# Start transfers, first normalisation, left tap and turns in a two-stream transformer kernel

## The chip, the cores and the metric

The program runs on all 8 NeuronCores of one Trainium2 chip. Each core takes 4 of the 32 sequences, alone: there is no exchange between cores. The metric is the device time in microseconds of the slowest core; the profiled execution is one such run, with its span from the first to the last instruction. TensorE makes matrix products and transposes into PSUM, VectorE (DVE), ScalarE (ACT) and GpSimd (POOL) compute element by element, SyncE (SP) only issues transfers here.

## The reference

```python
x = x + xattn0(layernorm(x), ctx)      # 16 heads of 16, 77 context tokens, D = 256
x = x + ffn0(layernorm(x))
x = x + xattn1(layernorm(x), ctx)
x = x + moe(layernorm(x))              # 16 experts, 4 of them per token, and a shared one

def ffn0(x):
    h = bit_linear(x, w1)              # rounds x per row to 8 bits, w1 to -1, 0, 1; 256 -> 1024
    h = conv1d(h, conv_w, width 3) + conv_b    # depthwise along the 256 positions, zero padded
    return bit_linear(silu(h), w2)     # 1024 -> 256
```

All tensors are float32; x is 32 x 256 x 256, ctx is 32 x 77 x 256.

## The kernel before

A core's 1024 tokens are cut into two streams of 512 tokens (two sequences each), numbered 0 and 1. Each stream has its own SBUF tiles and four PSUM banks A to D of 128 x 512. Both run the same list of steps (`front_steps`, then the experts): layer normalisation `ln`, keys, masked keys `kblk`, values `vals`, transposes `xT`, query product `q`, then per tile of 128 tokens the scores `sc` in three chunks of heads, transposes `pt` of the probabilities and products `av` with the values, then `oT` and `wo`; after it the feed-forward block (`quant`, `xsT`, `ffh` for eight blocks m of 128 hidden channels, magnitudes, `q2`, `w2`), the second attention, the gate, and 17 experts (`h1`, `h3`, `u`, `y`). Weights are shared by the streams, the six operands of each expert's product are split in a high and a low part.

Every engine runs one queue in order. On each, a step is a piece of a generator per stream, and the table `TURNS` says by a string of 0 and 1 which stream's piece comes next; this sets the whole order by hand. Semaphores carry the dependencies: `bank_full` and `bank_free` of each bank, `x_in`, `att_in` for loads, `xn_ready`, `taps_ready`, `conv_ready` and so on. A piece whose semaphore isn't there holds everything behind it on its engine.

*Start.* SyncE and ScalarE issue all loads at once, in the order of lines 427 to 439 and 755 to 760: rows of x (`xin`), context (`ctxT`), the four weights `att_w` of the first attention (number 0 query, 1 key, 2 value, 3 output), masks and biases. VectorE takes the statistics of the rows (line 945), then negated mean and variance (955, 956); GpSimd makes `rstd` with a power (1271) and `shift` (1273); ScalarE normalises into `xn` (829), issues the 2 MB of feed-forward weights `raw_w` behind that (770), and TensorE transposes `xn` (509). TensorE's products for keys are line 530, values 541, queries 573, scores 592, values' weighting 619. `kblk` is line 1299. The values go to DRAM and come back in another layout (SyncE 411 to 417). VectorE sums the absolute feed-forward weights (978).

*Left and right tap.* In `ffh` each block's bank (A for even m, B for odd) is read four times: ScalarE writes the centre tap with bias to `hid` (792) and the left tap to a tile of its own (796), VectorE adds the right tap (962) and frees the bank, GpSimd adds the left tap's tile (1328), ScalarE applies silu (800), TensorE transposes (683) and VectorE reduces the magnitudes (970). Behind the eighth block VectorE makes the scales (1171 to 1181) and runs `q2` (1190, 1201).

## Time and profile before

| | |
|---|---|
| median of 3 runs | 372.36 us (369.37 to 388.42) |
| profiled execution, its own time | 369.66 us |
| its span on the slowest core | 366.8 us |
| spans of the 8 cores | 364.8 to 366.8 us |
| mean granted TensorE clock of the cores | 0.980 to 0.991 |
| TensorE busy in the span | 333.1 us (91%) |
| VectorE busy | 226.1 us (62%) |
| ScalarE busy | 182.8 us (50%) |
| GpSimd busy | 179.5 us (49%) |

Busy shares are means over stages that are limited by different engines. A row of a timeline has the start in us, the duration, the engine and line, what is written from what, and in brackets how long the engine had been idle and who released it. In a group of instructions the two numbers behind the bar are the sum in us and the mean in ns. A granted clock of 1.00 is 2.4 GHz, 0.50 is 1.2 GHz. The chain that ended last is found by going back from the last instruction to what released it each time.

### The profile page before, as it was taken

The page shows a single profiled execution, that of the slowest core. Times are in us where ns is not written, and L with a number is a line of the kernel's source. Part 1 is how long each engine was busy: PE and PEld are TensorE (multiplying, and loading weights), DVE is VectorE, ACT ScalarE, POOL GpSimd, SP SyncE. Part 2 cuts the span into 40 slices and gives each one's busy share as a digit, 9 for nine tenths or more (in the row PEclk, how much of TensorE's full clock was granted, in tenths as well). Part 3 has the DMA queues.
Part 4 walks back from the last instruction along what each step waited for, and adds up shares of the span by engine and source line. Part 5 has one row for each costly group of instructions (what it writes and reads, how often), then busy time and mean ns, then how long its engine had stood idle before and what let it go on. Part 6 is the DMA issues. An engine that isn't in the chain of part 4 may idle for free.

```text
span 366.8 us, 5296 instructions; the slowest of 8 cores (364.8 to 366.8 us)
## 1 busy us (share of the span) xinstructions
PE 333.1 (91%) x1924; PEld 268.4 (73%) x1924; DVE 226.1 (62%) x485; ACT 182.8 (50%) x312; POOL 179.5 (49%) x138
## 2 busy tenths in 40 slices
PE   1899999998778658999999989999999999999995
PEld 1555889886446443576889857889888898888885
DVE  3356987676798999686867574554363424425323
ACT  1464445265968624375574654544454434525440
POOL 0379079312445439049100111776786686676591
PEclk9999999999989995999999999999999999999999
DMA  7957000000275000000013003472475452894003
GB/s 193 319 59 164 5 3 0 2 0 2 21 161 146 0 2 0 2 20 25 2 43 130 2 0 97 116 211 86 110 222 159 132 160 65 249 238 76 2 0 114
DMA packets 33444, 30.58 MB, mean 83 GB/s; under 512 B 22354, under 2 KB 25452, under 8 KB 33420
## 3 DMA queue, kind: packets, MB, share of 16 engines
q1 hardware_dynamic: 31620, 27.32, 28.5%
q10 hardware_dynamic: 1800, 2.94, 2.8%
q8 instruction: 15, 0.25, 0.3%
q14 instruction: 9, 0.07, 0.1%
HBM read 28.51 MB, written 1.74 MB: 82 GB/s over the span
## 4 chain that ended last, share of the span: by engine, by line
PE 72%; DVE 15%; ACT 7%; DMA 2%; issue 1%; POOL 1%; ACTq 1%; DVEq 0%; POOLq 0%
PE bank_B L732 12%; PE bank_A L732 12%; PE bank_D L619 7%; PE bank_D L746 7%; PE bank_C L746 7%; PE bank_A L592 4%; PE bank_B L592 4%; PE bank_C L605 4%; PE bank_D L573 2%; PE bank_B L645 2%; DMA att_w<-in_att_w 2%; ACT xn L829 2%; PE bank_C L573 2%; PE bank_D L541 2%; DVE arena L962 2%; DVE am_block L970 2%
## 5 line engine op out<-in xcount | busy, mean ns | idle before, releaser
L1337 POOL TENSOR_TENSOR arena<-arena 128x512 f32<-128x512 f32 x32 | 47.9, 1502 | 26.1 <-ACT arena L910 16.9
L1225 DVE TENSOR_TENSOR w_lo<-raw_w,w_hi 128x768 fp32r<-128x768 f32 x34 | 40.9, 1209 | 31.9 <-ACT w_hi L890 31.8
L1343 POOL TENSOR_TENSOR u_lo<-arena,u_hi 128x512 fp32r<-128x512 f32 x34 | 45.7, 1348 | 26.2 <-ACT u_hi L919 26.2
L1249 DVE TENSOR_TENSOR arena<-arena,bank_B 128x512 f32<-128x512 f32 x34 | 23.1, 686 | 49.5 <-POOL arena L1337 39.4
L1271 POOL TENSOR_TENSOR rstd<-var_eps,neg_half 128x4 f32<-128x4 f32 x8 | 8.1, 1014 | 92.4 <-DVE var_eps L956 92.4
L919 ACT ACTIVATE u_hi<-arena 128x512 fp32r<-128x512 f32 x34 | 21.3, 632 | 60.9 <-DVE arena L1249 58.7
L766 ACT ACTIVATE arena<-bank_C 128x512 f32<-128x512 f32 (+2 forms) x50 | 25.8, 528 | 48.4 <-PE bank_C L605 43.7
L619 PEld LDWEIGHTS bank_D<-vals,arena 128*128 128x128 f32 (+1 forms) x320 | 38.8, 192 | 2.2 <-issue 1.9
L619 PE MATMUL bank_D<-vals,arena 128*128 128x51 f32 (+3 forms) x320 | 39.1, 269 | 0.0
L1328 POOL TENSOR_TENSOR arena<-arena 128x510 f32<-128x510 f32 x16 | 20.7, 1298 | 20.8 <-DVE arena L962 20.8
L890 ACT ACTIVATE w_hi<-raw_w 128x768 fp32r<-128x768 f32 x34 | 28.1, 838 | 2.3 <-PE bank_D L746 2.2
L732 PE MATMUL bank_A<-xmT_hi,w_hi 128*128 128x512 f32 x68 | 27.2, 400 | 0.3 <-ACT arena L910 0.3
L732 PE MATMUL bank_A<-xmT_hi,w_lo 128*128 128x512 f32 x68 | 26.7, 392 | 0.0
L732 PE MATMUL bank_B<-xmT_hi,w_hi 128*128 128x512 f32 x68 | 26.6, 391 | 0.0
L732 PE MATMUL bank_B<-xmT_hi,w_lo 128*128 128x512 f32 x68 | 26.5, 390 | 0.0
L732 PE MATMUL bank_A<-xmT_lo,w_hi 128*128 128x512 f32 x68 | 26.5, 390 | 0.0
L732 PE MATMUL bank_B<-xmT_lo,w_hi 128*128 128x512 f32 x68 | 26.5, 389 | 0.0
L910 ACT ACTIVATE arena<-bank_A 128x512 f32<-128x512 f32 x34 | 19.7, 590 | 12.0 <-PE bank_A L732 12.0
L605 PEld LDWEIGHTS bank_C<-ident,arena 128*128 128x128 f32 (+1 forms) x160 | 19.2, 142 | 8.3 <-ACT arena L766 2.1
L605 PE MATMUL bank_C<-ident,arena 128*128 128x128 f32 (+1 forms) x160 | 25.0, 276 | 0.1
L783 ACT ACTIVATE arena<-arena 128x924 f32<-128x924 f32 (+1 forms) x32 | 21.4, 713 | 1.8 <-DVE arena L1098 1.7
L592 PE MATMUL bank_A<-arena 128*128 128x308 f32 (+2 forms) x64 | 20.8, 435 | 1.6 <-ACT arena L766 1.6
(172 smaller groups left out, 831.7 us busy)
## 6 DMA issues: line engine op xcount, KB each, us to landing
raw_w<-in_moe_w SPq DMA_DIRECT2D x34, 384.0 KB, 4.3
arena<-comb_rows SPq DMA_DIRECT2D x16, 512.0 KB, 6.4
raw_w<-in_ff_w ACTq DMA_DIRECT2D x4, 512.0 KB, 6.9
att_w<-in_att_w SPq DMA_DIRECT2D x6, 256.0 KB, 5.4
xin<-in_x SPq DMA_DIRECT2D x4, 256.0 KB, 7.0
out<-xr SPq DMA_DIRECT2D x4, 256.0 KB, 2.3
v_rows_scratch<-v_keys SPq DMA_DIRECT2D x4, 154.0 KB
v_rows<-v_rows_scratch SPq DMA_DIRECT2D x8, 72.0 KB, 3.0
```

Source lines behind the costliest of these rows:

```text
L592: mm = nc.tensor.matmul(bank[b][:, (lo - h0) * CTX:(hi - h0) * CTX], st.qT[:, o, t * P:(t + 1) * P], st.kblk[:, seq, o, lo - 8 * o:hi - 8 ...
L605: mm = nc.tensor.transpose(bank["C"][0:n, j * P:(j + 1) * P], st.prob[:, t % 2, r:r + n], ident[:])
L619: mm = nc.tensor.matmul(bank["D"][:, lo * VW:(hi + 1) * VW], st.probT[0:n, i, :], st.vals[0:n, t // (T // NB), c, 0:hi - lo + 1, :].rearra ...
L732: mm = nc.tensor.matmul(bank[b][:], w[:, k, :], x[:, k, :], start=j == 0, stop=j == 3 * KD - 1)
L746: mm = nc.tensor.matmul(st.yb[t // 2][:, t % 2 * D:(t % 2 + 1) * D], u[:, n % 2, t * P:(t + 1) * P], st.w2(w, n), start=n == 0 and j == 0 ...
L766: return nc.scalar.activation(out, src, func, **kw).then_inc(st.bank_free[b], 1)
L783: nc.scalar.activation(part, part, ACT.Exp, scale=HD ** -0.5).then_inc(st.p_ready, 1)
L890: nc.scalar.activation(st.w_hi[:, n % SPLIT_SLOTS, :], st.raw[:, n % RAW_SLOTS, :], ACT.Copy).then_inc(st.hi_ready, 1)
L1225: nc.vector.tensor_tensor(st.w_lo[:, n % SPLIT_SLOTS, :], st.raw[:, n % RAW_SLOTS, :], st.w_hi[:, n % SPLIT_SLOTS, :].bitcast(F32), ALU.su ...
L1249: nc.vector.tensor_tensor(st.m_t[:, n % 2, :], st.m_silu[:, n % 2, :], bank["B"][:], ALU.mult).then_inc(bank_free["B"], 1)
L1337: nc.gpsimd.tensor_tensor(st.m_silu[:, n % 2, :], st.m_silu[:, n % 2, :], st.comb_b[:, c % 2, j, :], ALU.mult).then_inc(st.u_ready, 1)
L1343: nc.gpsimd.tensor_tensor(st.u_lo[:, n % 2, :], st.m_t[:, n % 2, :], st.u_hi[:, n % 2, :].bitcast(F32), ALU.subtract).then_inc(st.ulo_read ...
```

## The change

Transfers: SyncE issues the first stream's rows and the head mask, waits for the first half of those rows (`x_in[0]`), issues value and query weights, waits for the key weights (`att_in[0, 1]`), and issues the second stream's context and rows. The row mask goes to ScalarE's queue. Output bias and weights, the 2 MB of feed-forward weights and the tap weights move behind the second stream's value rows on SyncE.

Start of TensorE: 28 matmuls of `ones` by `ones` (128 columns) into the second stream's bank B. The steps read `keys`, `ln`, `kblk`, `xT`, `vals`, `q` in the first layer. First `ln`: VectorE writes `xn` as (x - mean) * rstd; no negated mean, no `shift`. `kblk` yields between its two sequences. The query product writes bank C, then D; scores of chunk 0 wait for C alone, those of chunk 1 for D.

Left tap: for even m as before (its tile is used by every second block). For odd m ScalarE writes only the centre, and VectorE adds the left tap from the bank, then the right; silu waits for VectorE instead of GpSimd.

`TURNS` is new for all five engines; below its first line for VectorE.

```diff
-    steps = [("ln", 0), ("keys", 0), ("kblk", 0), ("vals", 0), ("xT", 0), ("q", 0)]
+    steps = [("keys", 0), ("ln", 0), ("kblk", 0), ("xT", 0), ("vals", 0), ("q", 0)]
-    "dve": "0001101100000000011110101100000001100001100000100000001101011011001011001000111000101110000000100101"
+    "dve": "0000011111000011111101000100000110000000001000001111000000010110010001111000001110000111100000001011"
@@ value_rows, SyncE
+                if l == 0 and st is streams[-1]:
+                    sp.dma_start(att_brow[:, 0, 1], dram["att_brow"][:, 0, 1]).then_inc(bo_in[0], 16)
+                    sp.dma_start(att_w[:, 0, 3], dram["att_w"][:, 0, 3]).then_inc(att_in[0, 3], 16)
+                    for i in range(FF_PIECES):
+                        sp.dma_start(raw_ff[i], dram["ff_w1" if i < FF_PIECES // 2 else "ff_w2"][:, ff_columns(i)]).then_inc(ff_in[i], 16)
+                    for name, tile in (("conv_w", conv_w), ("conv_b", conv_b)):
+                        sp.dma_start(tile[:], dram[name]).then_inc(conv_in, 16)
@@ SyncE, start
-            sp.dma_start(att_w[:, 0, 0], dram["att_w"][:, 0, 0]).then_inc(att_in[0, 0], 16)
             sp.dma_start(headmask[:], dram["headmask"]).then_inc(headmask_in, 16)
+            sp.wait_ge(streams[0].x_in[0], 16)
+            for i in (2, 0):
+                sp.dma_start(att_w[:, 0, i], dram["att_w"][:, 0, i]).then_inc(att_in[0, i], 16)
+            sp.dma_start(att_brow[0:CTX, 0, 0], dram["att_brow"][0:CTX, 0, 0]).then_inc(bv_in[0], 16)
+            sp.wait_ge(att_in[0, 1], 16)
@@ TensorE
+            pe.wait_ge(dve_setup, 1)
+            for _ in range(WARMUP):
+                nc.tensor.matmul(streams[-1].bank["B"][:, 0:P], ones[:], ones[:], start=True, stop=True)
-                        for o, b in enumerate("DC"):
+                        for o, b in enumerate("CD"):
-                        if t == 0 and c == 0:
-
-                            both_read(st, "CD", ("q", l))
+                        if t == 0 and c < 2:
+
+                            both_read(st, "CD"[c], ("q", l))
@@ ScalarE, conv_taps and ff_silu
+                if m % 2:
+                    centre.then_inc(st.taps_ready, 1)
+                    return
-                act.wait_ge(st.conv_ready, m + 1)
+                if m % 2:
+                    act.wait_ge(st.bank_free["B"], st.emptied("B", ("ffh", m)))
+                else:
+                    act.wait_ge(st.conv_ready, m // 2 + 1)
@@ VectorE, conv_right becomes conv_outer
+                if m % 2:
+                    st.links.mark(nc.vector.scalar_tensor_tensor(out=h[:, :, 1:S], in0=psum[:, :, 0:S - 1], scalar=conv_w[:, m, 0:1],
+                                                                 in1=h[:, :, 1:S], op0=ALU.mult, op1=ALU.add))
+                    yield
+                    st.links.wait()
@@ VectorE, ln
+                        if s == ("ln", 0):
+                            yield
+                            dve.wait_ge(st.rstd_ready, 1)
+                            for t in range(T):
+                                nc.vector.tensor_scalar(st.xn[:, t, :], st.xin[:, t, :], st.mv[:, t, 0:1], st.rstd[:, t:t + 1],
+                                                        ALU.subtract, ALU.mult).then_inc(st.xn_ready, 1)
```

The order on TensorE at the start, before; names end in the stream's number, line 509 transposes (eight per stream, two shown), 530 are keys, 541 values, 573 queries, 592 scores:

```order
L530 MATMUL bank_C0<-ctxT0,att_w 128x154 x4
L541 MATMUL bank_D0<-att_w,ctxT0 77x256 x4
L509 MATMUL bank_A0<-ident,xn0 128x128
L509 MATMUL bank_B0<-ident,xn0 128x128
...
L530 MATMUL bank_C1<-ctxT1,att_w 128x154 x4
L573 MATMUL bank_D0<-arena0,att_w 128x512 x2
L573 MATMUL bank_C0<-arena0,att_w 128x512 x2
L541 MATMUL bank_D1<-att_w,ctxT1 77x256 x4
L592 MATMUL bank_A0<-arena0 128x462
L592 MATMUL bank_B0<-arena0 128x154
```

And after the change (528 are the added matmuls, 543 keys, 518 transposes, 554 values, 586 queries, 605 scores):

```order
L528 MATMUL bank_B1<-ones 128x128 x28
L543 MATMUL bank_C0<-ctxT0,att_w 128x154 x4
L518 MATMUL bank_A0<-ident,xn0 128x128
L518 MATMUL bank_B0<-ident,xn0 128x128
...
L554 MATMUL bank_D0<-att_w,ctxT0 77x256 x4
L586 MATMUL bank_C0<-arena0,att_w 128x512 x2
L586 MATMUL bank_D0<-arena0,att_w 128x512 x2
L543 MATMUL bank_C1<-ctxT1,att_w 128x154 x4
...
L554 MATMUL bank_D1<-att_w,ctxT1 77x256 x4
L605 MATMUL bank_A0<-arena0 128x462
```

The first stream's value product went from ahead of its transposes to behind them; the second stream's keys, from ahead of the query product to behind it; its value product stays ahead of the first scores, and its transposes have come ahead of them too.

The order on VectorE in the feed-forward block, from the first stream's scales on, before (962 right tap, 970 magnitudes, 1190 and 1201 the two passes of `q2`):

```order
L1181 TENSOR_SCALAR inv20<-inv20 128x4
L962 SCALAR_TENSOR_TENSOR arena1<-bank_A1,conv_w,arena1 128x2x255
L970 TENSOR_REDUCE am_block1<-bank_C1 128x4
L1190 TENSOR_TENSOR arena0<-arena0,bank_D0 128x512 x2
L1201 TENSOR_SCALAR arena0<-arena0 128x512
L1190 TENSOR_TENSOR arena0<-arena0,bank_D0 128x512
L1201 TENSOR_SCALAR arena0<-arena0 128x512
L962 SCALAR_TENSOR_TENSOR arena1<-bank_B1,conv_w,arena1 128x2x255
L1190 TENSOR_TENSOR arena0<-arena0,bank_D0 128x512
L970 TENSOR_REDUCE am_block1<-bank_D1 128x4
L962 SCALAR_TENSOR_TENSOR arena1<-bank_A1,conv_w,arena1 128x2x255
L1201 TENSOR_SCALAR arena0<-arena0 128x512
```

And after it (971 left tap, 975 right tap, 982 magnitudes, 1208 and 1219 the passes of `q2`):

```order
L971 SCALAR_TENSOR_TENSOR arena1<-bank_B1,conv_w,arena1 128x2x255
...
L1199 TENSOR_SCALAR inv20<-inv20 128x4
L975 SCALAR_TENSOR_TENSOR arena1<-bank_B1,conv_w,arena1 128x2x255
L975 SCALAR_TENSOR_TENSOR arena1<-bank_A1,conv_w,arena1 128x2x255
L1208 TENSOR_TENSOR arena0<-arena0,bank_D0 128x512
L982 TENSOR_REDUCE am_block1<-bank_C1 128x4
L1208 TENSOR_TENSOR arena0<-arena0,bank_D0 128x512
L1219 TENSOR_SCALAR arena0<-arena0 128x512
L1208 TENSOR_TENSOR arena0<-arena0,bank_D0 128x512
L971 SCALAR_TENSOR_TENSOR arena1<-bank_B1,conv_w,arena1 128x2x255
L1219 TENSOR_SCALAR arena0<-arena0 128x512
```

Block 1 of the second stream (bank B1), whose right tap stood ahead of the scales, stands among them with both taps, and block 3's left tap (971) is among the passes of `q2`.

The order on SyncE, before, from its first transfer to the second stream's value rows:

```order
L427 DMA xin0<-in_x 128x2x256 x2
L431 DMA att_w<-in_att_w 128x512
L432 DMA headmask<-in_headmask 128x8
L434 DMA ctxT1<-in_ctxT 128x2x154
L427 DMA xin1<-in_x 128x2x256 x2
L437 DMA rowmask<-in_rowmask 128x40
L438 DMA att_brow<-in_att_brow 128x256
L439 DMA att_w<-in_att_w 128x512
L411 DMA v_rows_scratch<-v_keys0 77x32x16
L411 DMA v_rows_scratch<-v_keys1 77x32x16
L416 DMA v_rows0<-v_rows_scratch 128x9x16 x2
```

And after, to the feed-forward weights:

```order
L435 DMA xin0<-in_x 128x2x256 x2
L439 DMA headmask<-in_headmask 128x8
L442 DMA att_w<-in_att_w 128x512 x2
L443 DMA att_brow<-in_att_brow 77x256
L446 DMA ctxT1<-in_ctxT 128x2x154
L435 DMA xin1<-in_x 128x2x256 x2
L412 DMA v_rows_scratch<-v_keys0 77x32x16
L417 DMA v_rows0<-v_rows_scratch 128x9x16 x2
...
L412 DMA v_rows_scratch<-v_keys1 77x32x16
L417 DMA v_rows1<-v_rows_scratch 128x9x16 x2
...
L421 DMA att_w<-in_att_w 128x512
L423 DMA raw_w<-in_ff_w1 128x1024 x2
```

The loads of 431, 438 and 439 left their places; what stood on ScalarE's queue at 770 is at 423 here, behind both streams' values.

## Rows read from the trace of the kernel before

**Rows 1.** Busy time by stretch; brackets of the span: us from A to B, length, engines, PEclk, DMA
```profile
0.00:7.40 7.40, 0.00 (x0) 0.00 (x0) 1.96 (x11) 1.49 (x2) 0.19 (x4) 1.00 0.73 183
7.40:15.00 7.60, 5.98 (x17) 4.20 (x18) 3.10 (x18) 2.75 (x6) 1.21 (x2) 1.00 0.98 290
...
35.00:80.00 45.00, 44.90 (x318) 38.99 (x317) 35.81 (x80) 23.65 (x45) 21.00 (x13) 1.00 0.04 13
...
90.00:116.00 26.00, 19.68 (x94) 13.41 (x94) 20.82 (x37) 22.27 (x38) 13.63 (x12) 0.93 0.53 108
116.00:137.00 21.00, 14.20 (x89) 10.02 (x88) 20.64 (x53) 11.00 (x18) 8.14 (x7) 1.00 0.03 10
137.00:150.00 13.00, 10.41 (x26) 4.85 (x26) 10.03 (x15) 4.54 (x8) 8.86 (x8) 0.61 0.00 0
150.00:206.00 56.00, 55.89 (x371) 45.24 (x370) 42.88 (x96) 33.15 (x58) 14.48 (x10) 1.00 0.11 36
...
220.00:362.80 142.80, 142.37 (x818) 124.41 (x818) 62.67 (x91) 62.32 (x100) 92.70 (x66) 1.00 0.46 126
```

**Rows 2.** Timeline of the start: start us, us, engine, line, operation [idle before it]
```profile
7.17 0.75 DVE L945 BATCH_NORM_STATS2 stats<-xin 128x6 f32<-128x256 f32 x2 [1.41 <-DMA xin<-in_x]
...
7.46 2.39 PE L530 MATMUL bank_C<-ctxT,att_w 128*128 128x154 f32 x8 [7.46 <-DMA att_w<-in_att_w]
...
8.76 1.01 POOL L1271 TENSOR_TENSOR rstd<-var_eps,neg_half 128x4 f32<-128x4 f32 x1 [8.33 <-DVE var_eps L956]
...
10.17 0.60 ACT L829 ACTIVATE xn<-xin,shift,rstd 128x256 f32<-128x256 f32 x1 [3.75 <-POOL shift L1273]
...
11.41 3.65 PE L541 MATMUL bank_D<-att_w,ctxT 128*77 128x256 f32 x8 [1.56 <-DMA att_w<-in_att_w]
...
17.05 1.96 PE L573 MATMUL bank_D<-arena,att_w 128*128 128x512 f32 x4
...
20.56 1.89 PE L541 MATMUL bank_D<-att_w,ctxT 128*77 128x256 f32 x8
...
22.29 0.94 PE L592 MATMUL bank_A<-arena 128*128 128x462 f32 x2
```

**Rows 3.** The same timeline, from the second stream's scores to the full stretch
```profile
31.10 1.04 PE L592 MATMUL bank_A<-arena 128*128 128x462 f32 x2 [0.78 <-ACT arena L766]
...
35.84 1.00 PE L619 MATMUL bank_D<-vals,arena 128*128 128x51 f32 x8
...
40.28 0.25 DVE L1106 RECIPROCAL rsum<-bank_D 128x16 f32<-128x16 f32 x1
```

**Rows 4.** Groups of instructions by line and shape, 86 to 138 us
```profile
L1328 POOL TENSOR_TENSOR arena<-arena 128x510 f32<-128x510 f32 x16 | 20.7, 1298 | 20.8 <-DVE arena L962 20.8
...
L962 DVE SCALAR_TENSOR_TENSOR arena<-bank_B,conv_w,arena 128x510 f32<-128x510 f32 x8 | 5.9, 742 | 1.8 <-ACT arena L796 1.8
...
L796 ACT ACTIVATE arena<-bank_B,conv_w 128x510 f32<-128x510 f32 x8 | 5.4, 681 | 0.0
```

**Rows 5.** Chain that ended last, in order of time, 86 to 165: start us, us, what
```profile
115.65 0.20 DVE am L1171
...
129.15 0.66 DVE arena L962
...
136.75 1.02 POOL rstd L1271
```

**Rows 6.** Timeline, the two streams' first roundings of the activations
```profile
80.10 1.14 DVE L1145 TENSOR_SCALAR xn<-xn,inv 128x256 f32<-128x256 f32 x4
...
98.86 2.16 DVE L1145 TENSOR_SCALAR xn<-xn,inv 128x256 f32<-128x256 f32 x4
```

**Rows 7.** The same chain, second layer's query product of the first stream
```profile
141.91 3.75 PE bank_D L573 x4
...
148.65 0.70 ACT arena L766
```

**Rows 8.** Transfers issued in the first 60 us: count, size, us to landing
```profile
raw_w<-in_ff_w ACTq DMA_DIRECT2D x4, 512.0 KB, 6.9
```

More of the change, by code:

```diff
@@ L44 @@
 LAG = 2
+WARMUP = 28
 CHUNK = 2
@@ L818, in program @@
                         a.then_inc(st.bank_free["C"], 1)
-                    elif what in ("ln", "lnf", "mln"):
+                    elif what in ("ln", "lnf", "mln") and s != ("ln", 0):
                         yield
                         ln = LN_INDEX[s]
-                        src = st.xin if s == ("ln", 0) else st.xr
-                        if s == ("ln", 0):
-                            for half in range(2):
-                                act.wait_ge(st.x_in[half], 16)
-                        act.wait_ge(st.rstd_ready, 2 * (ln + 1))
+                        act.wait_ge(st.rstd_ready, 2 * ln + 1)
                         for t in range(T):
-                            nc.scalar.activation(st.xn[:, t, :], src[:, t, :], ACT.Identity, bias=st.shift[:, t:t + 1],
+                            nc.scalar.activation(st.xn[:, t, :], st.xr[:, t, :], ACT.Identity, bias=st.shift[:, t:t + 1],
                                                  scale=st.rstd[:, t:t + 1]).then_inc(st.xn_ready, 1)
-                        if s == ("ln", 0) and st is streams[0]:
-                            load_ffn()
                     elif what == "oT":
```

81 lines of the change are left out of this document (38 added, 43 removed).

## The prediction

> **What bounds the kernel now.** I read the stretches first, to see which engine is full where. TensorE is full from 35 to 80 us (44.90 of 45.00), from 150 to 206 (55.89 of 56.00) and from 220 to 362.8, the seventeen experts of both streams (142.37 of 142.80) [rows 1]. In those stretches another order of turns can't make its products shorter, it can only open gaps. What can be won lies between them, where TensorE waits: the first 7.4 us (nothing), 7.4 to 15 (5.98 of 7.60), and 90 to 150, the feed-forward block, with 19.68 of 26.00, 14.20 of 21.00 and 10.41 of 13.00 [rows 1]. In the feed-forward stretches the reader should look at the other columns: from 90 to 116 ScalarE has 22.27 of 26 and VectorE 20.82, from 116 to 137 VectorE alone is full (20.64 of 21), and from 137 to 150 the granted clock is 0.61, a mean over the two levels, so much of it at 1.2 GHz [rows 1].
>
> Then the start in order of time. The last first-stream rows land at 7.17, GpSimd raises the variances to the power at 8.76, ScalarE normalises from 10.17, but TensorE, which takes its work in order, has the value product ahead of the transposes; it starts at 11.41, when its weights land, and runs to 15.06 at the lower clock (3.65 us; the second stream's same product takes 1.89) [rows 2]. So the query product stands at 17.05 and the first scores at 22.29 [rows 2]; the second stream's first scores at 31.10, after a wait of 0.78 for the read-out of the query bank, and the first product with the values at 35.84 [rows 3]. From there on TensorE is full.
>
> **The change, part by part.**
>
> *The start.* Removed or moved: ahead of the first x rows and key weights nothing else competes now; value and query weights are asked for when the first half of the rows is there, the second stream's rows when the key weights are there, the feed-forward weights (2 MB) only behind the second stream's value rows on SyncE. Added: 28 matmuls of 128 columns on ones. VectorE normalises instead of ScalarE, from mean and rstd, so shift and negated mean drop out. The value product goes behind the transposes.
>
> Cost of the 28: the products of 256 columns took 1.89 us for four at the full clock, thus 0.24 per 128 columns, and 3.65 for four at the lower, 0.46 [rows 2]. That makes 6.6 us at best and 12.8 at worst from about 1.0 on: they end between 7.6 and 13.8. Before, 2.39 + 3.65 = 6.04 us of products ran low before the clock rose [rows 2], with a pause between. Unbroken work should do no worse; I take the end at 9.5, in the lower half of the bounds. Behind it, all at the full clock: keys 1.2 (half of 2.39) to 10.7; eight transposes 0.8 (between 15.06 and 17.05 lie they and one key product, 1.99 less 1.2) to 11.5. The rows should be normalised by then: 183 GB/s over 7.4 us are 1.35 MB [rows 1], while rows, context, key weights and identity are 0.99 MB now, so they are in at about 6; then the same 2.6 us to the end of the power, then four operations of VectorE of 0.28 (1.14 for four [rows 6]), about 10. Values 1.9 to 13.4, query two banks of 1.75 (1.96 is one with its tail) to 16.9, second stream's keys 1.0, transposes 0.8, values 1.9: first scores at 20.6, 1.7 earlier than before. Then scores 1.8 and the second query product 3.5: second stream's first scores at 25.9, 5.2 earlier than 31.10. TensorE and VectorE serve both streams, so the stretch that is full from 35 us is brought forward by about the mean, 3.4; some of it will be lost where VectorE starts its full stretch (its first reciprocal was at 40.28 [rows 3]). I take **-3.0**. Bounds: -5.2 if all of the second stream's lead counts, 0 if the 28 run low to the end (then keys end at 15, scores of the second stream about 30).
>
> The value loads, reads of x and the weights of the feed-forward each wait behind one another on SyncE now. Behind its wait for the key weights stand the second stream's context and rows; they land at about 10 by the 4 to 5 us that such a load needs here, and the second stream's statistics aren't due before the first stream's value read-out at about 13.5. Behind its wait for the second stream's value rows (about 21.5) stand the output weights and the 2 MB. They are issued at about 25 to 27.5; with the 6.9 us to landing of before [rows 8] the last is there at 34.5. The four sums over them stand in VectorE's order among the scores; the first comes after some eleven score chunks, about 31. Hidden, with little to spare for the first: **0**, and up to +3 if the small value packets slow it.
>
> *Query banks in the order C, D, and scores that wait only for the bank of their heads.* The read-out of the second bank (0.70 at 148.65 [rows 7]) then lies beside the first scores. In the first layer it is in the start's count (the 0.78 at 31.10); in the second layer it is **-0.7** for the first stream, 0 if the clock or another wait hides it.
>
> *The left tap.* For blocks 1, 3, 5, 7 of each stream ScalarE loses a pass of 0.68 and GpSimd an addition of 1.30, VectorE gains a pass like L962, 0.74 alone and 0.66 back to back [rows 4, 5]. In the chain of an odd block (bank, centre, left, right, silu, transposes, magnitude) this is 0.7 + 1.3 - 0.7 = 1.3 us less. In sum VectorE has 8 x 0.66 = 5.3 us more. Up to the first stream's last magnitudes (90 to 116) VectorE had 5.2 us idle and ScalarE was the fullest, so the four lefts (2.6) fit, and the shorter chain and four tap passes less (4 x 0.6 on ScalarE) bring the reduction of the magnitudes, at 115.65 before [rows 5], forward; going through the new order of both engines row by row with these durations I get about 1.8 us. Behind it VectorE was full for 21 us until GpSimd's power at 136.75 [rows 5]. There now stand the second stream's four lefts and the right tap of its block 1, which was ahead before: 5 x 0.66 = 3.3 us more, with nothing to hide it. Sum -1.8 + 3.3 = **+1.5**. Bounds: +5.3, if the first part gives nothing back, and -1.8, if the second part's idle on TensorE and the drop of the clock behind it swallow the extra.
>
> How VectorE's plain passes stand beside GpSimd bears on this. Four roundings took 1.14 us with GpSimd idle and 2.16 while it added a tap [rows 6]. The Trainium skill, "SBUF — State Buffer", section "Who interferes with whom", says that a VectorE tensor-scalar operation in its two-port mode and a GpSimd instruction exclude each other, and that whichever comes second waits for all of the other; a VectorE operation with one SBUF input outside that mode is not touched. By that rule the left tap, which reads PSUM and one SBUF operand, is free of it, and each addition that goes takes a lock away. By the rule the sum would be about 1.5 lower, 365.9; by the rows alone, where I saw roundings beside one addition only, I leave it out. It is rival B.
>
> *The rest of the turns.* In the full stretches I set 0: they are full before [rows 1] and the products are the same. In the last 4 us the order of the streams is exchanged, with the same two additions and stores.
>
> **The sum:** -3.0 - 0.7 + 1.5 = -2.2. The profiled execution took 369.66 us (span 366.8, 2.9 around it), below the median of 372.36; so 369.66 - 2.2 = 367.4.
>
> **The rivals.**
> A, the forecast, 0.50: 364 to 370.
> B, the locks and the clock, 0.20: the second pass of roundings costs 2.16 - 1.14 = 1.0 more beside one addition [rows 6], the second step of the quantisation at most as much; with half the additions gone I count 1.5 back. If TensorE's wait at 137 gets shorter too, the query product there, 3.75 us for one bank against 1.96 [rows 2, 7], is again at 2.4 GHz, 1.8 for a bank and 3.5 for both. Time: 367.4 - 1.5 = 365.9 without the clock, 362.4 with it. For it: the 13 us at 0.61 [rows 1] follow TensorE's wait for the statistics. Against: the chain from the last statistics over GpSimd and ScalarE to the transposes is not shortened by anything.
> C, slower, 0.15: VectorE becomes the bound for all of the feed-forward block, the lefts cost their full 5.3. Place: from the first left pass to the first stream's variances. -3.0 - 0.7 + 5.3 = +1.6, 371.3. It decides against the change once the block loses more than 3.7. For it: 20.82 of 26 and 20.64 of 21 [rows 1] with 5.3 to be added to 5.5 idle. Against: ScalarE had 22.27 of the first 26 and is relieved.
> D, the start does not move, 0.12: the 28 matmuls run low throughout or the rows land no sooner. 0 - 0.7 + 1.5 = +0.8, 370.5.
> E, the late 2 MB hold VectorE, 0.03: +3 on the forecast, 370.4, or more where it meets C.
>
> **How the numbers follow.** The likeliest is 367.4. 362.5 is B with the clock; 372 holds C with some lateness. Beyond them about 1 in 10 each at most. A measurement of this kernel tells 2%, 7.4 us, from no change: below 362.3 lie half of B and a start at its bound, 0.12; above 377 C with D and E together, 0.05; within 0.83.
>
> **What would show it.** Right: the first transposes before 12 us, at the granted clock 1.00 and their half of the duration; first scores near 20.6 and 25.9; full TensorE from about 32; VectorE full from the reduction of the magnitudes to the variances, that stretch near 24 us instead of 21; the four sums without a wait for a load; the expert stretch still 142.8. Wrong: the 28 still running after 12; VectorE with gaps in the feed-forward block; new gaps of TensorE in 35 to 80, 150 to 206 or among the experts; a wait of a sum for raw_w.

## The result, and the profile after

The changed kernel took 382.07 us (median of 6 runs, 376.11 to 416.65) against 370.05 for the kernel before in the same runs; the forecast was 367.4. Every ratio here and below, against the kernel before and with its 95% interval, leaves out the runs in which the cores of a die ran at a lower clock, and also any run more than 1.5% above the fastest of its kernel. For the change, three runs are left (376.11, 377.35, 380.44): slower by a ratio of 1.0205, interval 1.0145 to 1.0264. The second rule has a price here: the profiled execution, 383.71, in which a single core was late, is not in the ratio. With it the mean of four is 379.4, against 370.4 for the five such runs of before, 2.4%. So a ratio of a kernel in which single cores fall late understates its loss.

The first thing to see is the span of each core. Before, the eight lay between 364.8 and 366.8 us. After, in the profiled execution:

```profile
core 0: 365.1 us, clock 0.981
core 1: 369.4 us, clock 0.975
...
core 4: 369.4 us, clock 0.975
core 5: 381.9 us, clock 0.951
core 6: 363.4 us, clock 0.995
core 7: 367.8 us, clock 0.986
```

Core 6 is faster than any core of before and core 5 is 15 us slower; the time of the kernel is that of the last core. Which core is last changes from run to run (in the run of 380.44 it was core 0, with 378.6, and core 5 had 365.1). So the question is not what the change costs, but what makes a core fall out. The two cores of this one execution, the best and the worst, are read side by side.

The stretches of core 6 (columns as in [rows 1], whose rows these answer; the one from 42 to 66 is new):

```profile
7.40:15.00 7.60, 7.60 (x47) 5.87 (x46) 4.21 (x18) 1.75 (x4) 3.40 (x3) 1.00 0.53 156
35.00:80.00 45.00, 44.05 (x316) 38.70 (x315) 37.84 (x82) 21.64 (x42) 22.76 (x13) 1.00 0.19 56
42.00:66.00 24.00, 23.97 (x180) 21.38 (x178) 21.22 (x42) 11.64 (x22) 15.02 (x8) 1.00 0.07 19
90.00:116.00 26.00, 20.10 (x108) 14.18 (x106) 24.08 (x50) 20.94 (x35) 7.13 (x6) 1.00 0.55 116
116.00:137.00 21.00, 11.89 (x74) 9.21 (x74) 18.80 (x47) 7.66 (x13) 4.92 (x5) 0.94 0.00 1
137.00:150.00 13.00, 10.85 (x50) 6.23 (x50) 12.93 (x24) 4.80 (x8) 6.96 (x6) 0.96 0.00 1
```

The same for core 5, up to 80 us:

```profile
7.40:15.00 7.60, 5.18 (x40) 4.35 (x38) 4.04 (x10) 0.67 (x2) 3.58 (x3) 0.93 0.73 175
35.00:80.00 45.00, 41.32 (x231) 33.97 (x230) 31.07 (x59) 17.16 (x31) 20.06 (x13) 0.81 0.31 88
42.00:66.00 24.00, 21.73 (x101) 18.23 (x102) 13.30 (x26) 6.07 (x11) 7.11 (x6) 0.64 0.41 137
```

On core 6 TensorE is busy for all of the stretch from 7.4 to 15 us, and for 44.05 of the 45 us from 35 on. On core 5 it works at a mean clock of 0.64 from 42 to 66 and gets 101 matmul records done where core 6 has 180: it is "busy" for 21.73 us of it, at mostly 1.2 GHz. From 227 us, where core 5 begins its experts, it keeps the pace of core 6 (about 150 us from the gate to the last product on both, as on every core before). The product of the weight sums, TensorE's first step that needs all four sums, stands at 61.9 on core 5 and 45.4 on core 6: 16.5 of the 18.5 us by which it ends later are lost ahead of it. They are lost in two places.

**The first place, 8 to 20 us.** Core 6, timeline (answers to [rows 2]; 56 records are the 28 added matmuls):

```profile
1.07 8.29 PE L528 MATMUL bank_B<-ones 128*128 128x128 f32 x56 [1.07 <-DVE ones L1062]
...
9.52 1.38 DVE L1083 TENSOR_SCALAR xn<-xin,mv,rstd 128x256 f32<-128x256 f32 x4 [1.19 <-POOL rstd L1289]
...
10.25 0.27 PE L518 MATMUL bank_A<-ident,xn 128*128 128x128 f32 x1
...
11.23 1.89 PE L554 MATMUL bank_D<-att_w,ctxT 128*77 128x256 f32 x8
12.96 1.88 PE L586 MATMUL bank_C<-arena,att_w 128*128 128x512 f32 x4
```

Core 5:

```profile
9.70 0.75 DVE L951 BATCH_NORM_STATS2 stats<-xin 128x6 f32<-128x256 f32 x2 [4.98 <-DMA xin<-in_x]
...
12.26 3.19 DVE L1083 TENSOR_SCALAR xn<-xin,mv,rstd 128x256 f32<-128x256 f32 x4 [1.19 <-POOL rstd L1289]
12.40 2.57 POOL L1320 TENSOR_TENSOR arena<-kT,headmask 128x616 f32<-128x616 f32 x2 [0.18 <-ACT kT L828]
...
12.82 0.30 PE L518 MATMUL bank_A<-ident,xn 128*128 128x128 f32 x1 [1.33 <-DVE xn L1083]
13.95 0.47 PE L518 MATMUL bank_A<-ident,xn 128*128 128x128 f32 x1 [0.73 <-DVE xn L1083]
15.18 0.47 PE L518 MATMUL bank_A<-ident,xn 128*128 128x128 f32 x1 [0.54 <-DVE xn L1083]
...
16.09 3.62 PE L554 MATMUL bank_D<-att_w,ctxT 128*77 128x256 f32 x8
19.50 2.06 PE L586 MATMUL bank_C<-arena,att_w 128*128 128x512 f32 x3
```

The second half of the rows was there 2.7 us later than on core 6 (9.70 against 6.96). That alone would move the query product from 13.0 to 15.7. It stands at 19.50. The four normalisations, now VectorE's, took 3.19 instead of 1.38 us: the late rows brought them beside GpSimd's two products for the head-masked keys (L1320, 12.40 to 14.97), and one normalisation comes out behind each of these. TensorE, waiting between transposes, ran the values at 1.2 GHz (3.62 instead of 1.89). Core 4 has the same picture (3.19, query product at 16.99); the other six have 1.38. But core 4 ended at 369.4, with a granted clock of 1.00 from 42 to 66: this place alone did not make it the last core.

**The second place, 26 to 48 us.** Core 5 on SyncE's queue, on GpSimd and on VectorE:

```profile
28.24 0.31 SPq L412 DMA_DIRECT2D v_rows_scratch<-v_keys  x1
33.44 1.02 SPq L417 DMA_DIRECT2D v_rows<-v_rows_scratch  x2
...
37.77 4.82 SPq L423 DMA_DIRECT2D raw_w<-in_ff_w  x4
```

```profile
39.62 4.96 POOL L1332 TENSOR_TENSOR vals<-v_rows,rowmask 128x640 f32<-128x640 f32 x4 [6.84 <-DMA v_rows<-v_rows_scratch]
```

```profile
46.42 1.22 DVE L990 TENSOR_REDUCE wsum<-raw_w 128x1 f32<-128x1024 f32 x1 [6.22 <-DMA raw_w<-in_ff_w]
```

The 2 MB are issued at 37.77, not at 25 to 27.5, and VectorE stands 6.22 us in its first sum for them. The first sum waits on every core: 0.79, 3.63, 3.14, 2.78, 0.80, 6.22, 1.55 and 4.50 us on cores 0 to 7. The kernel before had it at 27.6 to 29.5 and waited on none. GpSimd's row shows a second thing: four passes in one piece, both streams' values. The new order has the second stream's ahead of the first's, so TensorE's first product with values (first stream) waits for the later of two trips through the scratch rows.

### The profile page after: what moved, and what is told of

It is laid out like the page before. It is cut to its first block, busy times and chain, and to the rows that moved or that the text cites. A ratio compares the mean times of both kernels' runs of the same rounds, so it can differ in the third digit from the quotient of the medians.

```text
span 381.9 us, 5394 instructions; the slowest of 8 cores (363.4 to 381.9 us)
## 1 busy us (share of the span) xinstructions
PE 349.2 (91%) x1980; PEld 284.7 (75%) x1980; DVE 238.7 (63%) x499; ACT 175.0 (46%) x296; POOL 169.7 (44%) x128
## 3 DMA queue, kind: packets, MB, share of 16 engines
q1 hardware_dynamic: 32572, 29.75, 27.6%
## 4 chain that ended last, share of the span: by engine, by line
PE 69%; DVE 18%; ACT 7%; DMA 2%; issue 2%; POOL 1%; DVEq 0%; SPq 0%; ACTq 0%; POOLq 0%
PE bank_A L745 12%; PE bank_B L745 11%; PE bank_D L632 8%; PE bank_D L759 6%; PE bank_C L759 6%; PE bank_C L618 4%; PE bank_A L605 4%; PE bank_B L605 4%; DVE arena L1208 3%; DMA xin<-in_x 2%; PE bank_D L554 2%; DVE arena L975 2%; DVE arena L1219 2%; DVE am_block L982 2%; PE bank_C L586 2%
## 5 line engine op out<-in xcount | busy, mean ns | idle before, releaser
L1243 DVE TENSOR_TENSOR w_lo<-raw_w,w_hi 128x768 fp32r<-128x768 f32 x34 | 45.4, 1345 | 39.9 <-ACT w_hi L896 39.7
L1364 POOL TENSOR_TENSOR u_lo<-arena,u_hi 128x512 fp32r<-128x512 f32 x34 | 47.0, 1386 | 30.0 <-ACT u_hi L925 30.0
L1358 POOL TENSOR_TENSOR arena<-arena 128x512 f32<-128x512 f32 x32 | 46.8, 1470 | 21.5 <-ACT arena L916 16.5
L925 ACT ACTIVATE u_hi<-arena 128x512 fp32r<-128x512 f32 x34 | 21.2, 632 | 57.4 <-DVE arena L1267 55.2
L632 PEld LDWEIGHTS bank_D<-vals,arena 128*128 128x128 f32 (+1 forms) x320 | 42.6, 206 | 5.4 <-issue 3.7
L632 PE MATMUL bank_D<-vals,arena 128*128 128x51 f32 (+3 forms) x320 | 42.7, 282 | 2.9 <-issue 1.7
L618 PE MATMUL bank_C<-ident,arena 128*128 128x128 f32 (+1 forms) x160 | 27.0, 291 | 2.2 <-ACT arena L789 2.0
L618 PEld LDWEIGHTS bank_C<-ident,arena 128*128 128x128 f32 (+1 forms) x160 | 20.5, 151 | 11.0 <-ACT arena L789 4.3
L605 PE MATMUL bank_A<-arena 128*128 128x308 f32 (+2 forms) x64 | 22.6, 461 | 1.3 <-DVE arena L1116 1.3
L1349 POOL TENSOR_TENSOR arena<-arena 128x510 f32<-128x510 f32 x8 | 10.5, 1311 | 28.8 <-DVE arena L975 28.8
```

The costliest lines, as they stand in the source:

```text
L605: mm = nc.tensor.matmul(bank[b][:, (lo - h0) * CTX:(hi - h0) * CTX], st.qT[:, o, t * P:(t + 1) * P], st.kblk[:, seq, o, lo - 8 * o:hi - 8 ...
L618: mm = nc.tensor.transpose(bank["C"][0:n, j * P:(j + 1) * P], st.prob[:, t % 2, r:r + n], ident[:])
L632: mm = nc.tensor.matmul(bank["D"][:, lo * VW:(hi + 1) * VW], st.probT[0:n, i, :], st.vals[0:n, t // (T // NB), c, 0:hi - lo + 1, :].rearra ...
L1243: nc.vector.tensor_tensor(st.w_lo[:, n % SPLIT_SLOTS, :], st.raw[:, n % RAW_SLOTS, :], st.w_hi[:, n % SPLIT_SLOTS, :].bitcast(F32), ALU.su ...
L1358: nc.gpsimd.tensor_tensor(st.m_silu[:, n % 2, :], st.m_silu[:, n % 2, :], st.comb_b[:, c % 2, j, :], ALU.mult).then_inc(st.u_ready, 1)
L1364: nc.gpsimd.tensor_tensor(st.u_lo[:, n % 2, :], st.m_t[:, n % 2, :], st.u_hi[:, n % 2, :].bitcast(F32), ALU.subtract).then_inc(st.ulo_read ...
```

## The experiments

The theory to begin with was that the late 2 MB alone throw cores out; its rivals were the left tap, and the waits at the start as such.

**e1_early_ff.** The 2 MB early again:

```diff
-                    for i in range(FF_PIECES):
-                        sp.dma_start(raw_ff[i], ...)     # behind the last value rows; conv_w, conv_b too
...
+                        if s == ("xT", 0) and st is streams[0]:      # ScalarE
+                            for i in range(FF_PIECES):
+                                act.dma_start(raw_ff[i], ...)
```

> The changed kernel, with the four 512 KB loads of the feed-forward weights (and conv_w, conv_b) issued by ScalarE behind the read-out of the first stream's transposes (about 12 us), as before the change, and all else as changed. Theory L (the late 2 MB): the first sum over raw_w, which waited 0.8 to 6.2 us on the eight cores, waits for nothing; the first products with the values come at about 33 to 34 on all cores, the last cores are no longer 5 to 17 us behind the first, and the time is 366 (364 to 369). Rival H (the waits and the new order of the first loads themselves make cores late): the first scores still come at 24 to 27 on some core, spans still differ by 8 us or more between cores, 374 to 380. Rival V (VectorE's longer feed-forward stretch, with the new drop of the granted clock at 120 to 132): spread stays small but the time is 371 or more.

Measured: 1.0396 (1.0323 to 1.0469), worse than the change, cores from 367.6 to 385.3. No sum waits any more, so the step on the sum was right as a place, and the theory that nothing but the late load makes cores late is gone: with the loads early something else does. The slowest core, TensorE's and GpSimd's rows and the stretches around:

```profile
41.28 1.89 PE L628 MATMUL bank_D<-vals,arena 128*128 128x51 f32 x8 [4.55 <-issue]
```

```profile
SPq L417 <- DMA v_rows_scratch<-v_keys: 14.0, 2, 10.2
```

```profile
POOL vals L1333 <- DMA v_rows<-v_rows_scratch: 10.2, 1, 10.2
```

```profile
36.00:42.00 6.00, 1.45 (x8) 0.99 (x7) 2.60 (x4) 0.58 (x1) 4.55 (x4) 0.95 0.85 200
42.00:72.00 30.00, 29.18 (x110) 24.25 (x110) 13.52 (x28) 6.81 (x13) 4.93 (x4) 0.50 0.06 17
72.00:78.00 6.00, 6.00 (x45) 5.42 (x45) 4.72 (x8) 2.50 (x6) 5.94 (x3) 0.99 0.00 0
```

SyncE waited 10.2 us for the first stream's write of 154 KB to the scratch rows, beside the 2 MB issued from 13.1; from the issue of the write (15.68) to the reading of its rows (26.18) it is 10.5. The second stream's rows were read back only from 32.2, both streams' values were made behind them, and TensorE stood 4.55 us. What followed cost more than the gap: 30 us at a granted clock of 0.50 with TensorE busy for 29.18 of them. The weight sums' product of TensorE stands at 60.9, against 48.1 on core 0, where the gap was 1.44 and the clock stayed at 1.00. A gap of nearly the same length did not cost the same on every core: behind 4.23 and 4.07 us cores 3 and 4 have a mean clock of 0.81 and 0.82 from 42 to 66, and the product at 55.5 and 55.2. The Trainium skill, "DMA: Bandwidth & Descriptors", section "Queues, rings and completion order", says that the queues of SyncE and ScalarE are served by the same 16 engines, which take packets from them by turns; the 10.5 us agree, where the same write took 4.1 before the 2 MB were asked for (core 6 after the change, issued at 14.02, its rows read from 18.12).

**e2_late_ff_alone.** The kernel before, with only the six loads moved behind the last value rows on SyncE.

> The kernel before the change, with only these six loads moved behind the second stream's value rows on SyncE. There VectorE's first sum over raw_w stands at 27.6 to 29.5, and the loads would land from about 35. Theory L: VectorE waits 6 us or more there on every core, TensorE's stretch from 35 to 80 gets a gap, on some cores with the granted clock below 1; time 377 (374 to 385), with spans of the cores wider apart than the 2 us of before. Rivals H and V: the wait is there but taken up by slack in the score stretch, 370 to 372.

Measured: 1.0280 (1.0242 to 1.0318). The first sum waited 7.1 to 9.5 us on every core, spans 369.2 to 377.4. The slowest:

```profile
DVE wsum L981 <- DMA raw_w<-in_ff_w: 8.8, 1, 8.8
```

So moving these loads is worth 10 us by itself, not nothing.

**e3_left_undone and e4_left_alone.** The left tap on ScalarE and GpSimd for all blocks in the changed kernel, and on VectorE for the odd blocks in the kernel before. The core of e4 (e3 is its reverse):

```diff
+                if m % 2:                                   # VectorE, ahead of the right tap
+                    nc.vector.scalar_tensor_tensor(out=h[:, :, 1:S], in0=bank[:, :, 0:S - 1], scalar=conv_w[:, m, 0:1], in1=h[:, :, 1:S], ...)
```

> The changed kernel with ScalarE and GpSimd taking the left tap of all eight blocks again (GpSimd's addition for an odd block right behind that for the even one), all else as changed. Theory L: the late start stays as it is, so the time stays near that of the change, 378 to 382, and the first stream's reduction of the magnitudes comes about 2 us later while the stretch from there to the variances is 2 to 3 us shorter. Rival V: the time falls by 4 or more, to 376 or less, and the clock's drop at 120 to 132 is gone.

> The kernel before the change, with only the left tap of the odd blocks moved to VectorE (both passes in one turn, the strings of turns as before). Theory L: within 2 us of the kernel before, 370 to 372. Rival V: the full 5.3 us of the eight passes, 375, with the clock below 1 at 120 to 132 on most cores.

Measured: e3 1.0185 (1.0098 to 1.0271), where the change has 1.0205; e4 1.0047 (1.0023 to 1.0071), 1.7 us. The left tap is not the cause, as expected.

**e5_vals0_first and e7_early_vals0.** One turn of GpSimd's string exchanged, so that the first stream's values come first; e7 has the early loads of e1 too.

```diff
-    "pool": "0011011000000001...
+    "pool": "0011010100000001...
```

> The changed kernel with one turn of GpSimd's string exchanged: the first stream's values ahead of the second stream's, as before the change. Theory C (two chains end at the same place: the values through the scratch rows and GpSimd, and the late 2 MB in VectorE's first sum): the first product with the first stream's values comes at about 31 to 32 where it came at 35 to 37, but the first sum over raw_w still waits for its load, longer than now, and the core that is last stays last by the load: 377 to 381, spans of the cores still 5 us or more apart. Rival G (GpSimd's order alone is the cause, and the wait of the sum is only slack): 368 or less.

> Both: the 2 MB issued at about 12 us as in e1_early_ff, and the first stream's values first on GpSimd. In e1_early_ff TensorE stood 4.5 us on the slowest core for the first product with values (41.3), because the second stream's scratch rows landed at 37.4 and both streams' values had to be made behind that. Theory C: that product now needs the first stream's rows alone, which were asked for at 24 to 26 and land at about 30: it comes at 32 to 34, the granted clock stays at 1.00 from 36 to 66, and the time is 368 (366 to 372). Rival D (the transfers as such, whatever the order, make some core late): 376 or more, with the clock at 0.50 on some core from 42.

Measured: e5 1.0169 (1.0116 to 1.0223), not to be told from the change, with the first sum still waiting 0.6 to 4.4 us. The first product with values did not come at 31 to 32 but at 34.6 to 36.0 on the cores that started well: with the late loads it was limited by the scores ahead of it (on core 6 of the change TensorE's last wait ahead of it is 1.17 us for an exponential at 32.28), so that part of my expectation was wrong. e7 has one run that can be compared, 374.89, too few for a ratio; expected was 368. Its trace tells more: no gap at the first product with values and no core at 1.2 GHz from 42 to 66. But cores 2 and 4 still ended 4 to 8 us behind the others (373.1 and 372.3 against 365.0 to 368.0). They are two of the four on which the normalisation was slow (2.4 to 3.2 us), those with the query product latest, at 19.23 and 18.48; core 3, with it at 16.62, ended at 367.0. Core 4:

```profile
11.63 3.17 DVE L1084 TENSOR_SCALAR xn<-xin,mv,rstd 128x256 f32<-128x256 f32 x4 [1.20 <-POOL rstd L1290]
```

**e6_no_hold.** The changed kernel without SyncE's two waits at the start.

```diff
-            sp.wait_ge(streams[0].x_in[0], 16)
...
-            sp.wait_ge(att_in[0, 1], 16)
```

> The changed kernel without SyncE's two waits at the start (for the first half of the rows and for the key weights), the order of its transfers kept. Theory C: the chain from the value weights over the scratch rows is as late or later, since more competes with the first loads; the time is 378 to 386 and the spread of the cores stays. Rival H (the holding back is the cause): the second stream's rows land sooner, the cores lie within 3 us, and the time is 370 or less.

Measured: 1.0355 (1.0323 to 1.0388). The holding back is worth 1.5% by the two ratios; without it four cores have their query product at 18.9 to 19.5.

**e8_spread_vals0.** One 512 KB load behind each write and each reading of the scratch rows.

> The first stream's values first, and the 2 MB in four pieces on SyncE: one behind each write of the scratch rows and one behind each reading of them (about 15, 21, 23, 28 us). Theory C: the first sum finds its load, the scratch rows are late by one 512 KB load at most (about 3 us) and not by four; the first product with values at 32 to 33, all cores within 4 us, 366 (363.5 to 369), below the kernel before. Rival D: 374 or more.

One run that can be compared, 371.15, too few for a ratio. The trace is of another run, of 385.95. In it no sum waits for its load, but on core 2 (381.2) the second stream's rows, with two loads ahead of them, are read back from 31.84 and GpSimd waits 12.2 us for them; the product of the weight sums comes at 56.6 there and at 45.5 to 46.5 on six others. Spreading the load over the whole chain hits the second trip through the scratch rows.

**e9_keys_behind_rows.** The changed kernel with one wait:

```diff
                         if s[1] == 0:
                             pool.wait_ge(headmask_in, N_HEADMASK)
+                            pool.wait_ge(st.xn_ready, T)
```

> The changed kernel with one wait more: GpSimd starts a stream's head-masked keys only when VectorE has normalised that stream's rows. Theory P (the two engines get into each other's way): on the late cores VectorE's four normalisations took 3.19 us beside GpSimd's keys, where they take 1.38 alone, TensorE waited between the transposes and its clock fell, so the query product came at 17 to 19.5. Now the four take 1.4 on every core and the query product comes at 13 to 15.5. The load of the 2 MB still holds the first sum, so the time falls only by what the last core loses less: 372 to 377. Rival Q (late rows alone, nothing to do with GpSimd): query products at 17 and later stay, 378 to 382.

Measured: 1.0106 (1.0053 to 1.0159). It looks like half of the loss, but rests on two runs, 373.46 and 374.21. Three others, 381.94, 382.02 and 382.65, have one or two single cores at 380.1 to 380.8 and are not in it; with them the mean of five is 378.9, beside 379.4 for the change. So this run settles the mechanism, and not how much it is worth. The four normalisations take 1.38 us on all eight cores, those that are late too:

```profile
11.77 1.38 DVE L1083 TENSOR_SCALAR xn<-xin,mv,rstd 128x256 f32<-128x256 f32 x4 [1.19 <-POOL rstd L1289]
```

and the query product comes at 12.9 to 15.2 on every core. That separates the two theories: the rows are as late as in the change (up to 9.23), only GpSimd stands back. The Trainium skill, "SBUF — State Buffer", section "Who interferes with whom", says that a tensor-scalar pass of VectorE in its two-port mode and a GpSimd instruction shut each other out, the later of the two waiting for all of the other; the normalisations of the change that end one by one behind GpSimd's passes of about 1.27 us agree. No row names the mode.

The profiled execution is the one of 382.02, and it shows what the late 2 MB do with this interference gone. Core 3:

```profile
core 3: 380.2 us, clock 0.960
```

```profile
42.04 1.22 DVE L990 TENSOR_REDUCE wsum<-raw_w 128x1 f32<-128x1024 f32 x1 [6.56 <-DMA raw_w<-in_ff_w]
```

```profile
42.00:66.00 24.00, 19.81 (x75) 15.87 (x75) 16.20 (x32) 6.31 (x11) 2.22 (x2) 0.59 0.24 75
```

Its query product stood at 14.94, yet it ended almost as late as core 5 of the change. GpSimd's order of the values is still the new one, but TensorE's wait for them is 0.32 us; the first sum waited 6.56 us, the clock has a mean of 0.59 behind it, and the weight sums' product stands at 55.4. Core 1 is the same (5.92 us, 380.1); on the six others the sum waited 1.6 to 4.0 and the spans are 365.2 to 370.8.

**e10_combined.** All three repairs: GpSimd behind the rows, the first stream's values first, the 2 MB at 12 us.

> All three repairs on the changed kernel: GpSimd's keys behind the normalised rows, the first stream's values first, the 2 MB issued by ScalarE at about 12 us. In e7_early_vals0, which has the last two, the cores whose query product came at 13.5 to 14 ended at 365.0 to 367.4, those at 18.5 and 19.2 at 372.3 and 373.1. By theory P every core is of the first kind: 368.5 (366.5 to 370.5), spans within 4 us, no worse than the kernel before. Rival: the scratch rows of the second stream behind the 2 MB make some core late all the same, 374 or more.

Measured: 0.9986 (0.9967 to 1.0006), six runs from 368.89 to 369.97, and no single core falls late in them. In the profiled one the cores lie within 4.1 us (2.0 before), the slowest and the fastest:

```profile
core 1: 367.5 us, clock 0.986
core 2: 363.4 us, clock 0.986
```

**e11_combined_no_warm** (WARMUP = 0) **and e12_combined_left_undone.**

> e10_combined without the 28 matmuls on ones (WARMUP = 0). The key product, transposes and value product then run at 1.2 GHz as before the change (2.4, 1.6 and 3.65 us instead of 1.2, 0.8 and 1.9): 2 to 4 us later at the first scores, and so 370 to 372. Rival: the start isn't on the path that ends last, the time is that of e10_combined.

> e10_combined with the left tap of all blocks on ScalarE and GpSimd again. In the kernel before the change the left tap on VectorE cost 1.7 us (e4_left_alone, 1.0047); in this order of turns, which was made for it, I expect nothing to +1 from undoing it: 367.5 to 370. Rival: 1.5 less than e10_combined, as the other way round.

Measured: 1.0066 (1.0030 to 1.0101) and 1.0054 (1.0026 to 1.0081). Beside e10 the 28 matmuls are worth about 3 us (two runs; first scores at 21.0 to 25.1 without them, 20.4 to 22.5 with them), and the left tap on VectorE about 2.5: more than I expected, in this order of turns, while the same edit in the old order costs 1.7. In three more runs of e12 (376.52, 377.62, 380.29), not in its ratio, one core fell late, at 374.7 to 378.5; none of the six of e10 has such a core, and why was not tried.

**e13_combined_ff_late and e14_combined_vals1_first.** From e10, one repair taken back each time.

> e10_combined with the 2 MB back where the change has them, behind the second stream's value rows on SyncE. Theory: the first sum over raw_w waits 1 to 4 us on every core, the first column of the feed-forward comes at 86 to 91 instead of 85.6 to 88.8, and the time is 373 (371 to 376). If the late load is harmless once GpSimd and VectorE are apart: 369.4, as e10_combined.

> e10_combined with GpSimd's order of the change, the second stream's values first. Theory: TensorE waits 2 to 5 us for the first product with values (38 to 41 instead of 35 to 37), as in e1_early_ff, on some core with the clock at 1.2 GHz behind it: 378 (374 to 384). If that wait came only from the late start of some cores in e1: 370.

Measured: 1.0103 (1.0060 to 1.0146) and 1.0403 (1.0352 to 1.0454). With the late loads the first sum waits again on every core, 1.8 to 5.4 us, and the three runs of the ratio lose about 4 us; in a fourth, 380.55, the profiled one, the core that waited 5.4 ended at 378.7. With the second stream's values first beside early loads TensorE waits 1.2 to 5.8 us for the first product with values; on core 3 (5.8) the clock then has a mean of 0.61 from 42 to 66:

```profile
PE bank_D L628 <- issue: 5.8, 1, 5.8
```

```profile
42.00:66.00 24.00, 23.18 (x106) 19.23 (x106) 11.12 (x24) 6.63 (x12) 4.94 (x4) 0.61 0.02 5
```

The two edits are not independent: the order of the values costs little (e5 against the change) as long as the loads are late, and 15 us once they are early.

**e15_combined_halves.** e10 with two of the four loads early and two behind the second stream's value rows.

> e10_combined with only the first two of the four loads issued by ScalarE at 12 us and the other two behind the second stream's value rows. Theory: the third sum, at about 39.5, still finds its load, and the scratch rows are behind 1 MB instead of 2: the same as e10_combined or up to 1 us less, 368.4 to 369.4. If the third sum waits: 371 or more.

Measured: 0.9973 (0.9949 to 0.9997), nine runs from 368.18 to 369.83: the only kernel here whose interval lies below the kernel before, by about 1 us. Its interval overlaps that of e10. The third sum finds its load on seven cores and waits 0.16 us on one.

Taken together: with all three repairs the loss is gone (e10), and each one taken back alone brings the late cores back: GpSimd beside the normalisations in e7 (374.89, one run), the late loads in e13, the order of the values in e14.

## Why the prediction was wrong

**The step that failed first** is the pricing of the late 2 MB: "Hidden, with little to spare for the first: 0, and up to +3". I had the loads issued at 25 to 27.5, landing by 34.5, and the sum due at 31. On the best core they were issued from 29.35 and the sum waited 1.55 at 33.5; on core 5, from 37.77. Alone in the old kernel the move costs 10 us (e2), in the repaired one 4 (e13), and on single cores more: with the first place repaired, two cores of e9 ended at 380. The working has two mistakes. By its own numbers the load was not hidden: issued at 25 and 6.9 us on its way, the first of the four was there at 31.9 and the last at 34.5, for a sum due at 31. And it took one time for all eight cores, from the profile of one: the chain through the scratch rows (write, wait, read, write, wait, read) ends at different times on different cores, and the time of the kernel goes by the worst. Even on core 6, where the second stream's write was issued at 21.53 as forecast, its rows were read only from 26.68 and the loads came behind that. This was rival E; its mechanism was right, its chance of 0.03 and its price of +3 were not.

**The second** is "then four operations of VectorE of 0.28 (1.14 for four)". Alone they take 1.38, and beside GpSimd's head-masked keys 3.2. I had the row that shows this, four roundings at 1.14 and at 2.16 beside one addition of GpSimd [rows 6], and used it only for what the change takes away (rival B), never for the four passes that it adds on VectorE while GpSimd works. On the cores whose rows are late by about 2 us the two meet. With the two other causes repaired and this one left (e7) two cores ended at 372 and 373; with this one repaired too (e10) none ended above 368.2 in six runs.

**The third** was missed altogether: the new order of GpSimd's turns, values of the second stream ahead of the first's. I looked at the orders of TensorE, VectorE and ScalarE there, and not at GpSimd's. It costs 15 us where the early loads delay the second trip (e14), little beside the late ones.

**The price of a late core** was mis-sized too: I counted a wait as its own length. Behind gaps of 4 to 6 us of TensorE ahead of its full stretch the granted clock has a mean of 0.50 to 0.82 from 42 to 66 (e1, e14), where it is 1.00 behind gaps up to 2.6; in the worst case 4.55 us became some 12 at the product of the weight sums (60.9 against 48.1 on core 0).

**Right**, on the cores that don't fall out. First scores at 20.48 on core 6 (forecast 20.6), the second stream's at 25.47 (25.9), the 28 matmuls over and the keys begun at 9.2 (9.5). The full stretch, though, is only about 1 us earlier, not 3.0: the first product with values came at 34.89 against 35.84, as it waited for the exponentials behind the scores. VectorE's stretch from the reduction of the magnitudes to GpSimd's power is 24.3 us, as forecast:

```profile
110.44 0.19 DVE L1189 TENSOR_REDUCE am<-am_block 128x4 f32<-128x32 f32 x1
...
134.77 1.02 POOL L1289 TENSOR_TENSOR rstd<-var_eps,neg_half 128x4 f32<-128x4 f32 x1 [6.48 <-DVE var_eps L963]
```

The part ahead of it fell by more than the 1.8 forecast: from the first column of the feed-forward (85.86; 87.4 before, read from TensorE's timeline) to this reduction there are 24.6 us against 28.2 [rows 5], 3.7 less. So left tap and new turns together are -3.7 + 3.2 = -0.5, not +1.5. (28.2 is the core of [rows 5]; on six of the eight before it is 27.6, so -3.0 + 3.2 may be nearer.) And the split was luck in part. With the left tap given back in the same turns the second part is no shorter (24.5 to 25.2 us in e12, 24.5 to 24.7 in e3), for VectorE then stands idle for some 2 us of it, while the first part is 25.9 to 26.6 instead of 24.6. So in this order of turns moving the tap costs nothing behind the reduction and gains ahead of it, and the 3.2 can't be booked to the tap as the prediction did. Its passes cost what was counted:

```profile
L1349 POOL TENSOR_TENSOR arena<-arena 128x510 f32<-128x510 f32 x8 | 10.5, 1311 | 28.7 <-DVE arena L975 28.7
...
L971 DVE SCALAR_TENSOR_TENSOR arena<-bank_B,conv_w,arena 128x510 f32<-128x510 f32 x8 | 5.9, 737 | 0.0
...
L805 ACT ACTIVATE arena<-bank_A,conv_w 128x510 f32<-128x510 f32 x8 | 5.4, 676 | 0.0
```

The query product behind it ran at 2.4 GHz on core 6 (1.96 and 1.88 for its two banks, against 3.75 [rows 7]), which was rival B with the clock. That was not so on every core: core 0 has 3.75 again, and from 120 to 132 us the granted clock fell to a mean of 0.61 to 0.86 on six cores (1.00 on cores 5 and 6), where before only two had 0.86 and the others 1.00. This new drop stays with the three repairs (0.75 to 0.87 on seven cores of e10) and without the left tap on VectorE (0.72 to 0.86 on six cores of e12), so it does not need the tap; what in the new order brings it was not tried, and what it costs was not measured by itself. Core 6 as a whole, 363.4, lies 1.4 to 3.4 us below the cores of before (364.8 to 366.8), around the -2.2 of the sum. Had all cores been like it, the forecast would have stood, but it is the best of eight: e10, with no late core, is no faster than the kernel before. Rival C (VectorE as the bound) fell with e3, rival D (the start doesn't move) with the first scores.

How much of the loss belongs to each cause in the changed kernel itself is not settled: taking GpSimd's interference away gives between nothing and half, depending on which runs are counted (e9), changing the order alone nothing outside the interval (e5), and the late loads cost 4 us or more once the two others are gone (e13). Why a core's rows come 1 to 3 us later than another's in one execution was not tried. They did so before the change too (7.11 to 9.28), but there the query product still came within 1.9 us on all cores (16.54 to 18.39); after it, within 6.5 (12.96 to 19.50).

## What to carry to other kernels

On eight cores a forecast has to be made for the core with the latest transfer, not for the mean one: for each load that is moved later, ask how much later it may land on one core in eight before an engine stands, and what that gap then does to TensorE's clock. When work is moved to VectorE, look at what GpSimd does at that moment, on the late cores too. And in a new order of turns read every engine's order at the places where streams meet, the quiet ones' as well.

## What the runs showed of the hardware

A gap of TensorE of 4.55 us was followed by 30 us at a granted clock of 0.50, although TensorE was busy for 29.18 us of them (e1_early_ff, core 1); I had expected it back sooner. It is the worst case and not a rule: in the same execution gaps of 4.23 and 4.07 us were followed by means of 0.81 and 0.82 over 24 us, and a gap of 2.69 by 0.70 (core 5). A write of 154 KB could be read back 4.1 us after its issue, and 10.5 us after it beside 2 MB that another engine had issued 2.6 us before. Four normalisations of VectorE took 1.38 us alone and 3.19 beside two GpSimd passes (2.57 together; the change, cores 6 and 5). And cores that run the same program get the same rows up to 2.7 us apart in one execution (6.96 and 9.70).
